# A space-filling-curve sort by bounds on either side of each key, value tiles of two batches in three buffers, and conv weights asked for one phase earlier

### Which function is being tuned?

```python
def sorted_indices(coords):                      # 4 orders of the 512 points of each batch
    q = quantize(coords); qt = q[..., [1, 0, 2]]
    keys = [morton(q), morton(qt), hilbert(q), hilbert(qt)]      # 30-bit integers
    return [argsort(kk, axis=1) for kk in keys]  # stable: equal keys stay in index order

def graph_features(feats, inds, perm, W_lin, b_lin):             # windows of 10 along each order
    x = concat_over_4_orders([center, feats[inds] - center])[..., perm]   # 10 x 256 per point
    q = x.astype(float16).reshape(points, 10, heads, 32)
    attn = softmax(q @ q.T / sqrt(32))
    return (attn @ q) @ W_lin.T + b_lin

f1 = max_over_10(lrelu(instance_norm(W_conv1 @ graph_features(feats, ...))))   # 32 channels
f2 = max_over_10(lrelu(instance_norm(W_conv2 @ graph_features(f1, ...))))      # 64 channels
x = x + lrelu(instance_norm(W_conv3 @ concat([feats, f1, f2])))
```

### What was edited?

It has three parts. **Sort:** two bounds are made for every key, `keyUp` and `keyDown` (`make_bounds`), between the key and its neighbours in value. In a row with tile `t`, the tiles before `t` are compared with one bound and the tiles after `t` with the other, so that a sign is never zero and the equal keys fall on the right side by themselves; only a key's own tile needs the index. ScalarE's activations become one on each side, 128 to 384 wide, and VectorE compares the own tile (128 wide) in every row and counts the tiles before the last one (384 wide) in methods 1 to 3. PE's counting goes, and so does `equals`. To leave room for the bounds the keys get another bit form (8 closing steps in place of 4).

**Values:** for O = 32 the tile becomes as for O = 64, without zeros; the scratch order of the batches is changed (`at_r`) so that one run holds two batches. `VRING` becomes 3 for both stages.

**Conv weights:** `ConvWeights` is loaded by SP as the first thing in `attend1`.

The core of the diff:

```diff
         def signed_tiles(m):
-            return KC if m < METHODS - 1 else KC - 1
+            return KC if m == 0 else KC - 1
...
                     for t in range(signed_tiles(m)):
-                        nc.scalar.activation(signs[t][:], keysB[:, row * N:(row + 1) * N], ACT.Sign, scale=-1.0,
-                                             bias=key[:].bitcast(F32)[:, at:at + 1], accum_out=order[:, row:row + 1, t]).then_inc(signed, 1)
+                        for side, (limit, first, end) in enumerate(((keyUp, 0, t), (keyDown, t + 1, KC))):
+                            if first == end:
+                                continue
+                            u = count % KC
+                            if last_use[u]:
+                                act.wait_ge(signed, last_use[u])
+                            nc.scalar.activation(signs[u][:, 0:(end - first) * P], keysB[:, row * N + first * P:row * N + end * P], ACT.Sign,
+                                                 scale=-1.0, bias=limit[:, at:at + 1],
+                                                 accum_out=order[:, side, row:row + 1, t]).then_inc(signed, 1)
...
+                def make_bounds(h):
+                    cols = slice(h * HALF, (h + 1) * HALF)
+                    dve.wait_ge(key_ready, h + 1)
+                    go(vec.tensor_scalar(keyOut[:, cols], key[:, cols], 1, None, ALU.bitwise_or))
+                    go(vec.tensor_scalar(keyUp[:, cols], key[:, cols].bitcast(F32), 1.0 - 2.0 ** -24, None, ALU.mult))
+                    away = keyOut[:, cols].bitcast(F32)
+                    go(vec.tensor_tensor(keyDown[:, cols], keyUp[:, cols], away, ALU.min))
+                    vec.tensor_tensor(keyUp[:, cols], keyUp[:, cols], away, ALU.max).then_inc(bounds, 1)
                 make_keys(0)
+                make_bounds(0)
...
-                        vec.scalar_tensor_tensor(out=equals[b][t][:], in0=keysB[:, row * N:row * N + (t + 1) * P],
-                                                 scalar=keyF[:, at:at + 1], in1=earlier[:, (KC - 1 - t) * P:N], op0=ALU.is_equal,
-                                                 op1=ALU.mult, accum_out=ties[:, row:row + 1, t]).then_inc(tied, 1)
-                    if signed_tiles(m) < KC:
-                        vec.tensor_scalar(below[b % 2][:], keysB[:, row * N:(row + 1) * N], keyF[:, at:at + 1], None, ALU.is_lt, ALU.add,
-                                          accum_out=order[:, row:row + 1, KC - 1]).then_inc(counted, 1)
+                        vec.scalar_tensor_tensor(out=own[compares % KC][:], in0=keysB[:, row * N + t * P:row * N + (t + 1) * P],
+                                                 scalar=keyF[:, at:at + 1], in1=earlier[:], op0=ALU.subtract, op1=ALU.is_lt,
+                                                 accum_out=inner[:, row:row + 1, t]).then_inc(compared, 1)
+                        if t >= signed_tiles(m):
+                            vec.tensor_scalar(below[counts % KC][:, 0:t * P], keysB[:, row * N:row * N + t * P], keyUp[:, at:at + 1], None,
+                                              ALU.is_lt, ALU.add, accum_out=order[:, 0, row:row + 1, t]).then_inc(counted, 1)
...
-        self.vT = [s.sb(f"vT{u}", [P, VPART * PAIRBLK * SUBS, 2, P // 2 if self.G == 1 else O]) for u in range(VRING)]
+        self.vT = [s.sb(f"vT{u}", [P, VPART * PAIRBLK * SUBS, 2, O]) for u in range(VRING)]
...
-                for pair in range(2):
-                    sp.dma_start(self.vT[u][rows, 0:subs, pair, a * O:(a + 1) * O],
-                                 bass.AP(values, at + (h * QB + pair * 2 + a) * O, [[row, SPAN], [SUB * row, subs], [1, O]])
+                sp.dma_start(self.vT[u][rows, 0:subs].rearrange("p s r o -> p s (r o)"),
+                             bass.AP(values, at + (h * QB + a * 2) * O, [[row, SPAN], [SUB * row, subs], [1, 2 * O]])
...
+                        at_r = r if banks > 1 else r % 2 * 2 + r // 2
...
-VRING = 2
+VRING = 3
...
-                                if G == 1:
-                                    mm = nc.tensor.matmul(made[0][pair * 2 * O:(pair + 1) * 2 * O, cols], vT[part % VRING][:, x, pair, :],
-                                                          probT[u][:, y:y + SROWS], start=False, stop=True, skip_group_check=True)
                                 for a in range(2):
                                     rows = slice(a * STEP, (a + 1) * STEP)
-                                    mm = nc.tensor.matmul(made[a][pair * O:(pair + 1) * O, cols], vT[part % VRING][rows, x, pair, :],
+                                    dst = made[0][(pair * 2 + a) * O:(pair * 2 + a + 1) * O] if G == 1 else made[a][pair * O:(pair + 1) * O]
+                                    mm = nc.tensor.matmul(dst[:, cols], vT[part % VRING][rows, x, pair, :],
                                                           probT[u][rows, y:y + SROWS], start=False, stop=True, skip_group_check=True)
...
-            @block.sync
-            def _(sp):
-                sp.dma_start(w[:], D["conv3"].rearrange("p (k o) -> p k o", o=P)).then_inc(loaded, 16)
-                pe.wait_ge(loaded, 16)
+                pe.wait_ge(weights.loaded, 16)
```

More of the change, by code:

```diff
@@ L273, in phase_sort @@
         keysB = s.sb("keysB", [P, METHODS * B * N])
+        keyOut = s.sb("keyout", [P, METHODS * BT], I32)
+        keyUp = s.sb("keyup", [P, METHODS * BT])
+        keyDown = s.sb("keydown", [P, METHODS * BT])
         signs = [s.sb(f"signs{u}", [P, N], BF16) for u in range(KC)]
[L275 to L281, removed]
+        below = [s.sb(f"below{u}", [P, N], BF16) for u in range(KC)]
+        own = [s.sb(f"own{u}", [P, P], BF16) for u in range(KC)]
+        order = s.sb("order", [P, 2, METHODS * B, KC])
+        inner = s.sb("inner", [P, METHODS * B, KC])
+        earlier = s.sb("earlier", [P, P])
         keyP = [s.ps(f"keyP{h}", [HALF, P]) for h in range(2)]
         lowP = s.ps("lowP", [P, 2, 3 * B])
-        laterP = s.ps("laterP", [P, KC - 1, METHODS * B])
         (step, low_ready, low_turned, key_ready, keyT_ready, turned, keys_out, lstep, earlier_ready) = (
@@ L336, in _ @@
                 mm.then_inc(low_turned, 1)
[L337 to L340, removed]
-                            mm = nc.tensor.matmul(laterP[:, s0, row:row + 1], equals[row % B][t][:, s0 * P:(s0 + 1) * P], one[:],
-                                                  start=(t == s0 + 1), stop=(t == KC - 1))
-                    mm.then_inc(eq_used, 1)
                 turn_keys(0)
@@ L348, in _ @@
                 turn_keys(1)
[L349 to L353, removed]
-                for row in range(B // 2, METHODS * B):
-                    count_later(row)
+                context.multiply_others(pe, B - 2, B)
             @block.scalar
@@ L457, in _ @@
                 keyF = key[:].bitcast(F32)
+                make_bounds(1)
+                dve.wait_ge(bounds, 2)
                 dve.wait_ge(earlier_ready, 1)
-                go(vec.memset(one[:], 1.0))
+                compares = counts = 0
                 for row in range(METHODS * B):
@@ new lines, in _ @@
+                dve.wait_ge(compared, compares)
+                dve.wait_ge(counted, counts)
+                go(vec.tensor_scalar(order[:, 0, B:, KC - 1:KC], order[:, 0, B:, KC - 1:KC], 2.0, -float(N - P), ALU.mult, ALU.add))
+                dve.wait_ge(signed, sum(B * (2 * signed_tiles(m) - 1 - (signed_tiles(m) == KC)) for m in range(METHODS)))
+                go(vec.tensor_tensor(order[:, 0], order[:, 0], order[:, 1], ALU.add))
+                go(vec.tensor_scalar(order[:, 0], order[:, 0], float(N - P), 0.5, ALU.add, ALU.mult))
@@ L492 @@
+                go(vec.tensor_tensor(T["rank"][:].rearrange("p (a t) -> p a t", t=KC), order[:, 0], inner[:], ALU.add))
 BLK = 12
@@ L1172, in phase_conv3 @@
         z = s.sb("z", [P, RT, N])
-        loaded, made, var_ready, std_ready, step = (s.sem(n) for n in ("loaded", "made", "var", "std", "step"))
+        made, var_ready, std_ready, step = (s.sem(n) for n in ("made", "var", "std", "step"))
         with nc.Block() as block:
```

93 lines of the change are left out of this document (46 added, 47 removed).

### What does the profiler show before the change?

The page is one execution under the profiler, slowest core; times in us unless marked ns, Lnnn a source line. Parts: engine busy times, 40 slices in busy tenths (PEclk is TensorE's granted clock), DMA queues, the critical chain, the costliest instruction groups (busy, mean ns, idle before and its releaser), DMA issues. The chain is left out here.

```text
span 1167.9 us, 26493 instructions
## 1 busy us (share of the span) xinstructions
PE 933.9 (80%) x10400; PEld 665.1 (57%) x10400; DVE 758.2 (65%) x1844; ACT 460.4 (39%) x913; POOL 362.1 (31%) x272
## 2 busy tenths in 40 slices
PE   2892387788869799897389999939987699985898
PEld 1671255556545466676178999937435455552675
DVE  6899997887979488999433232374432389863542
ACT  0899565753327555333012222240002178760100
POOL 0000037998822587885020000000000256520000
PEclk9995597998979899999689999979998799997799
DMA  4773233222233834662044545405526538501000
GB/s 137 292 244 108 62 87 74 36 37 47 38 87 98 142 46 60 87 80 40 9 138 136 159 137 159 138 2 183 147 82 221 214 115 318 192 32 36 1 1 18
DMA packets 156158, 123.70 MB, mean 106 GB/s; under 512 B 52601, under 2 KB 130233, under 8 KB 154514
## 3 DMA queue, kind: packets, MB, share of 16 engines
q1 hardware_dynamic: 155394, 117.97, 38.3%
q10 hardware_dynamic: 656, 4.23, 0.9%
HBM read 109.84 MB, written 12.32 MB: 105 GB/s over the span
## 5 line engine op out<-in xcount | busy, mean ns | idle before, releaser
L568 POOL TENSOR_TENSOR stage_diff<-win_ext,win_F 128x960 f16<-128x960 f32 x88 | 165.5, 1883 | 55.0 <-DVE stage_hi L729 41.7
L1071 ACT ACTIVATE attend_prob<-attend_centred 124x480 f32<-124x480 f32 x88 | 52.3, 594 | 137.1 <-DVE attend_centred L1114 137.1
L1309 DVE TENSOR_SCALAR attn_qT<-proj_qp,attn_bq,attn_gq 128x256 f32 x32 | 17.4, 544 | 122.9 <-ACT attn_sq L1288 122.9
L980 POOL TENSOR_TENSOR attend_pnorm<-attend_prob,attend_inv 124x480 f32<-124x480 f32 x88 | 86.8, 986 | 24.6 <-DVE attend_inv L1127 24.3
L369 ACT ACTIVATE sort_signs<-sort_keysB,sort_key 128x512 bf16<-128x512 f32 x120 | 84.8, 714 | 18.4 <-DMA sort_keysB<-scratch_keys 18.4
L1107 DVE TENSOR_REDUCE attend_top<-attend_score 124x32 f32<-124x480 f32 x88 | 56.1, 638 | 49.4 <-PE attend_score L1014 49.0
L1042 PE MATMUL attend_outp<-stage_FX,stage_WX 128*64 128x240 f32 (+3 forms) x352 | 75.7, 395 | 6.6 <-DMA stage_vT<-scratch_values 6.6
L1014 PEld LDWEIGHTS attend_score<-stage_hi,stage_diff 128*60 128x60 f16 x1376 | 49.6, 114 | 29.6 <-issue 23.9
L1261 PE MATMUL proj_qp<-core_xnT,attn_wq 128*128 128x256 f32 x256 | 63.5, 392 | 2.3 <-DMA attn_wv<-in_Wv_dram 1.8
L1026 PE MATMUL attend_prob_t<-core_ident,attend_pnorm 124*128 124x124 f32 x344 | 57.9, 291 | 9.3 <-POOL attend_pnorm L980 7.9
L1725 PE MATMUL cross_score<-cross_kT,cross_qblock 128*128 128x512 f32 x128 | 61.8, 608 | 3.2 <-POOL cross_qblock L1806 2.6
(11 more groups left out here) (328 smaller groups left out, 2202.8 us busy)
## 6 DMA issues: line engine op xcount, KB each, us to landing
binary_base<-in_fmean_dram SPq DMA_DIRECT2D x8, 1344.0 KB, 8.6
cross_raw<-in_fw_dram SPq DMA_DIRECT2D x24, 448.0 KB, 7.0
sort_ctxT<-in_ctxT_dram SPq DMA_DIRECT2D x8, 1024.0 KB, 7.0
attn_wq<-in_Wq_dram SPq DMA_DIRECT2D x32, 256.0 KB, 2.9
attn_wk<-in_Wk_dram SPq DMA_DIRECT2D x32, 256.0 KB, 3.3
attn_wv<-in_Wv_dram SPq DMA_DIRECT2D x32, 256.0 KB, 3.7
att_wo<-in_Wo_dram SPq DMA_DIRECT2D x32, 256.0 KB, 2.7
stage_vT<-scratch_values SPq DMA_DIRECT2D x64, 120.0 KB, 5.5
```

The costliest lines, as they stand in the source:

```text
L568: return nc.gpsimd.tensor_tensor(out[:, :, 0:size], spread, f.unsqueeze(3).to_broadcast([P, QB, size, WIN]), ALU.subtract)
L980: nc.gpsimd.tensor_tensor(pnorm[g % 2][:, 0:n, 0:K].rearrange("p r (h w) -> p r h w", w=SPAN), prob[g % 3][:, 0:n * HEADS].rearrange("p (r ...
```

### How fast was the old version?

| | us |
|---|---|
| median of 3 runs | 1169.45 (1167.97 to 1170.92) |
| the profiled execution, its own time | 1169.7 |
| its span, first to last instruction | 1167.9 |
| `phase_sort` | 13.7 to 135.8 |
| `order0` | 136 to 190 |
| `attend0` | 190 to 332 |
| `order1` | 336 to 400 |
| `attend1` | 400 to 560 |
| `phase_conv3` | 561 to 581 |

### What was predicted before the run?

VectorE was taken to end the sort, POOL to pace the first attention, PE to be near its limit in the second. Terms -8.0 - 0.7 + 1.5 - 4.2 - 2.0 - 2.6 = -16.0 took 1169.7 to 1153.7; range 1149 to 1164.

### Faster or slower?

New time over old: 0.9843, so faster.

The changed kernel takes **1153.49 us** (median of 4 runs, 1148.56 to 1154.17) against 1170.18 for the kernel before, a ratio of **0.9843** with a 95% interval of 0.9803 to 0.9884. A second measurement of the same kernel gave 0.9865 (0.9833 to 0.9898). The forecast was 1154, 0.987 of 1169.45. The total is right; the terms under it are not all right, and one has the wrong sign.

The account below looks back on a forecast made before the run.

Parts of the forecast that it names:

- Sort: Start to rank: ScalarE becomes last, VectorE waits some 7 us; -8.0 us (-7 to -9).
- Clearing: Place rows of both orderings: POOL's clearing costs VectorE 0.84 us per us; -0.7 in stage 0, +1.5 in stage 1.
- Value waits of the first attention: First attention: PE's waits of 2.99 and 1.24 us for value tiles go; -4.2 us, bounds -1.2 and -4.6.
- Value wait of the second attention: Second attention: PE's wait of 2.34 us for a value tile goes; -2.0 us, bounds 0 and -2.3.
- My third rival: Both attentions: value waits only move, the transfer itself being late; attention gives nothing, 1160 us; chance 0.08.
- Weighing: First attention's weighing matmuls: 32 smaller records on four tiles in place of 16, in about 0.7 us; no cost.
- The second rival: First attention's weighing: four tiles take turns on one PSUM bank; +77 us, about 1230; full turns 0.05, pairs 0.05.
- The point from which the change is slower: First attention's weighing: kernel slower than before once the 32 records take about 1.4 us.
- Conv: Conv start: weights loaded 160 us earlier are there when PE starts; -2.6 us, bounds -1 and -2.6.

Follow-up runs that it names:

- e_again: The changed kernel as it is, profiled a second time; 1149.4 us, ratio 0.9865 to the kernel before.
- the balance edit: Changed kernel with the third tile of the sort's last four rows moved from ScalarE to VectorE; 1148.95 us, ratio 0.9869.
- e_sort: Only the sort part of the change, on the kernel before; 1156.2 us, ratio 0.990.
- e_clear: Changed kernel with value tiles kept in one place for both attentions and cleared once by POOL in the sort; 1141.68 us, ratio 0.9794.
- e_ring2: Changed kernel with two value buffers in place of three, new tile layout and issues kept; 1147.93 us, ratio 0.984.
- e_conv: Only the early conv weights, on the kernel before; 1164.51 us, ratio 0.9963.

### Why was the prediction right, and where it was not?

**Sort, right.** -7.5 for -8.0, by the mechanism named: ScalarE last, VectorE idle for 6.98 where 7 was said, activations on the slope. The last 16 rows began at 89.67, within 88.3 to 90.0, and took 37.6. What I did not see is that this start moves by two microseconds between executions. PE paces it, and PE's first matmuls after the wait for the context transfer run at half clock for a while in some executions (granted clock 0.50 from 45.4 to 48.4 in after, 1.00 from 43.9 to 48.0 in `e_again`); first after, then `e_again`:

```profile
44.45 5.40 PE L217 MATMUL sort_kp<-sort_ctxT,sort_wk 128*128 128x512 f32 x8 [3.37 <-DMA sort_ctxT<-in_ctxT_dram]
```

```profile
43.93 3.70 PE L217 MATMUL sort_kp<-sort_ctxT,sort_wk 128*128 128x512 f32 x8 [2.15 <-DMA sort_ctxT<-in_ctxT_dram]
```

Without the balance edit the rank is at 128.2 and 127.8 (`e_sort`) in the first kind and at 125.9 to 126.2 in four executions of the second. In the kernel before it did not matter, since VectorE was last: 135.8 with either. `e_clear`, with 3.70 and a rank at 128.6, is the exception, by PE's wait for the second keys.

**Clearing, right in price.** 0.84 us of VectorE per us of POOL gave -0.7 and +1.5. The place rows beside the clearing went from 8.43 to 7.50 in `order0` and from 8.43 to 10.06 in `order1`, there before and after:

```profile
352.56 8.43 DVE L729 TENSOR_SCALAR stage_hi<-core_iota,points_rank 128x512 bf16<-128x512 f16 x16
```

```profile
338.12 10.06 DVE L732 TENSOR_SCALAR stage_hi<-core_iota,points_rank 128x512 bf16<-128x512 f16 x16
```

For the whole stages the table's means give -0.8 (54.6 to 53.9) and +0.9 (72.9 to 73.8, or +1.3 from `e_ring2`), and `e_clear` confirms the price at three times the size. By its own terms the first figure should have been -0.8, and the clearing itself took 3.05, not 2.8.

**Value waits of the first attention: right in sign, too large, and half misattributed.** The step that failed is taking the length of one profile's waits as the gain. Three executions with the old tile took 136.3, 130.9 and 132.9, nine with the new one 130.3 to 131.7: in the mean 133.4 to 130.9, **-2.5** and not -4.2 (nor the -6.0 of the one pair). Three executions that lie 5.4 apart do not fix that mean well. `e_sort` had 3.4 us of such waits in four pieces and was as short as the new tile, because POOL runs ahead and loses little: beside a wait of 1.56 it idles 0.18. In `e_conv`, with 132.9, one wait left a hole of 1.53 in POOL. First `e_sort`, then `e_conv`:

```profile
256.10 1.01 POOL L989 TENSOR_TENSOR attend_pnorm<-attend_prob,attend_inv 124x480 f32<-124x480 f32 x1 [0.18 <-DVE attend_inv L1136]
257.07 1.88 POOL L577 TENSOR_TENSOR stage_diff<-win_ext,win_F 128x960 f16<-128x960 f32 x1
257.16 0.63 PE L1051 MATMUL attend_outp<-stage_FX,stage_WX 128*64 128x240 f32 x4 [1.56 <-DMA stage_vT<-scratch_values]
```

```profile
269.52 1.88 POOL L568 TENSOR_TENSOR stage_diff<-win_ext,win_F 128x960 f16<-128x960 f32 x1 [1.53 <-PE attend_score L1016]
```

So what a wait cost in these three is, for the most part, the hole that it left in POOL: 3.33, 1.53 and 0.2 go with 136.3, 132.9 and 130.9. Such a hole differs from execution to execution, and I had read one. And two buffers would have done.

**Value wait of the second attention: wrong.** -2.0 forecast, +3.0 in the pair of profiles, about -0.7 in the mean over all executions with a spread of eight. The wait did go, but the step that priced a part asked for earlier at nothing else failed: no term of the sum stood for what a burst of transfers does to PE, 5.6 us of holes with three buffers against 3.8 with two. My third rival had a form of this (the waits only move), at 0.08 and for the wrong reason. The kernel before already showed three such holes; I read past them because the profile named no releaser.

**Weighing, right.** 0.62 for 32 records with both row halves in one PSUM bank, 0.67 for 16 before. The second rival, some 77 us, is out. (The point from which the change is slower is 1.30 by the prediction's own terms, not 1.4.) The Trainium skill's page "TensorEngine Tiling (Array Packing)", section "Restrictions and Gotchas", says that different row tiles cannot use one PSUM bank at the same time; the trace, with 0.62, does not agree. The rule of its page "PSUM — Partial Sum Buffer", section "PSUM bank collisions raise a hardware error", goes by one bank and one group of 32 partitions; the trace agrees with it, though that section quotes the wider rule too.

**Conv, right and a little small.** The way to the first matmul shrank by 2.6; the whole by about 3 in the mean, as fewer of the eight matmul pairs took 1.8 to 2.1 us in place of 1.02 (two in after, three in the kernel before and a fourth in part).

So the total came out at 1153.5 for 1154 by luck, because errors cancelled: against the one pair of profiles the first attention gave 1.8 more than forecast, the conv 1.4 and the clearing 0.8 more, the sort 0.5 less and the second attention 5.0 less. An execution of this kernel moves by more than that: the kernel before had runs from 1158 to 1175, and the untouched rest of the program took between 578 and 589.

### What carries over to other kernels?

A wait in one profile is a price only on the engine that sets the pace; look at what that engine lost beside it, and at two or three executions, before adding it to a sum. A further buffer lets loads start earlier but also lets more of them start at once: when the engine that reads them shows idle time with no releaser, pace the issues over the steps that the buffer has gained. And where an engine comes to wait for its neighbour, as VectorE now does for ScalarE, count the work that can cross over row by row, since one row too many turns the wait round.

### What did the runs show of the hardware that I had not expected?

With three buffers PE lost 3.6 to 7.1 us in the second attention, in pieces of 0.2 to 2.5 us, where the 8 issues of a part (120 KB each, in runs of 512 B) went out at once, and none where the same bytes went two issues per tick. Ahead of each piece a packet of the instruction queue q8 had come late, 6.5 us or more after the one before. POOL memsets of together 5.34 us held one 0.20 us step of VectorE for 3.26, though the two touch no common data. And four tiles of the array wrote one PSUM bank from two row halves at the pace of two banks: 0.62 us for 32 records.
